# Masking the causal diagonal of the attention maxima: a scan on DVE in place of mask matmuls on TensorE

## The chip, the core and the metric

One core of one Trainium2 chip. The metric is the device time of one execution of the kernel, in microseconds. Engines are named as in the profile: PE (TensorE matmul) and PEld (its weight loads), DVE (VectorE), ACT (ScalarE), POOL (GpSimd), SP (SyncE, the DMA queue).

## The reference

Eight sequences of 1024 tokens with 256 features go through two layers. Each layer is a layer norm, then an attention and a feed-forward part on the normed input, both added to the residual. In layer 0 the attention is causal with 16 heads of 16 features and the feed-forward part routes each token to one of 8 experts. In layer 1 the attention is not masked (its input goes through a log map, its queries are scaled by a metric from a small network) and the feed-forward part is a pair of butterfly networks around a GELU.

What matters here is the causal attention of layer 0:

```python
qkv = encodings @ attn_W + attn_b
qkv = qkv.reshape(b, n, H, 3 * HS).transpose(0, 2, 1, 3)
q, k, v = jnp.split(qkv, 3, axis=-1)
scores = jnp.einsum('bhki,bhqi->bhkq', k, q) / math.sqrt(HS)
mask = jnp.arange(n)[:, None] <= jnp.arange(n)[None, :]
scores = jnp.where(mask, scores, jnp.float32(NEG_INF))
prob = jax.nn.softmax(scores, axis=2)
combined = jnp.einsum('bhkq,bhkl->bhql', prob, v)
```

A query sees the keys up to its own position. The softmax needs the maximum over those keys for each query.

## The kernel before, in words

The work is 16 blocks: each of the 8 sequences once in layer 0 and once in layer 1, in the order 0, 0, then layer 1 and layer 0 in turn, then 1, 1. A block has four groups of four heads (64 groups in all; group n belongs to block n // 4). A group goes through these stages:

- `qk`, `qk_rest`, `stack`: queries and keys, each split in three bf16 parts and stacked by DMA into `qstack` and `kstack` (three slots).
- `max`: for each head j (4), query tile t of 128 (8) and key half of 512 (2), one matmul of queries by keys into one of three PSUM banks `max` (L922), and a DVE reduce over the keys that writes the negated maximum to `maxes` (L1235). In layer 0 a matmul goes only up to the end of the diagonal tile: the widths are 128, 256, 384 and 512. Where it ends at the diagonal (`max_diagonal`, one half for each t, so 8 for each head and 1024 in all), a second matmul adds -1e30 to the forbidden keys of the last 128 columns: `ident_bf` as weights, the triangle `causal` as the moving side (L925).
- `max_join`: DVE takes the minimum of the two halves' negated maxima into `negmax` (L1246). `max_turn`: PE turns it, DVE splits it in three bf16 parts (L1255 to L1261), three DMAs put these as rows under `qstack`. So the score matmul subtracts the maximum by itself.
- `score`: PE computes keys by queries (L890, two banks), ACT takes the exponential into `prob` (L1100); on the diagonal POOL zeroes the forbidden part (L1644). `product`: four matmuls by the values, side by side (L909).
- Around them run the fills (norm turns, projections, experts, metric, feed-forward), all through two PSUM banks `fill`, whose results DVE or ACT evict.

The scores of group n run beside the maxima of group n + 1 and the `qk` of group n + 2. Each engine runs its part of one common order, so an engine that waits holds all that stands behind. `stages()` gives each stream of stages due times (the maxima of the next group are spread over the first 0.88 of a group) and `Desk` merges the streams: a list scheduler that keeps a clock for each engine with assumed costs (`PE_COST`, `parts_of`, `AFTER`) and picks, among the stages that could start, the one due first. A change of a cost therefore moves stages of the whole kernel.

PE waits for a max bank through `dve_max`, three maxima back. Two layer-1 stages use a DVE scratch `junk`: `hy_square` (L1300) and `o_proj` (L1522).

Of the kernel before, what the change touches and what calls it, by code (L numbers as in the profile page):

```python
# [12 lines left out]
BF16 = mybir.dt.bfloat16  # L13
# [4 lines left out]
P = 128  # L18
# [19 lines left out]
SCALE = HS ** -0.5  # L38
NEG = -1.0e30
BIG = 3.0e38  # L40
# [196 lines left out]
def parts_of(kind, args):  # L237

    if kind == "score":
        n, hq, kt, j = args  # L240
        out = [("act", 0.13 + 0.44 * width_of(kind, args))]
        return out + [("pool", 0.66)] if j == QH - 1 and diagonal(n, hq, kt) else out
    if kind == "product":
        return [("act", 0.6)] if args[2] == key_tiles(*args[:2]) - 1 else []
    if kind == "max":
        return [("dve", 0.15 + 0.54 * width_of(kind, args))]
    if kind == "qk":
        return [("act", 0.69)] if layer(args[0]) == 0 else [("act", 0.6), ("dve", 0.7)]
    if kind == "qk_rest":
        return [("dve", 0.74), ("pool", 1.8)] if layer(args[0]) == 0 else [("dve", 0.42), ("pool", 2.95)]  # L250
    if kind == "values":
        return [("dve", 0.7)] if layer_of(args[0]) == 0 else [("act", 0.6)]
    if kind == "o_proj":
        return [("dve", 0.7)] if layer_of(args[0]) == 0 else [("dve", 2.5)]
    return AFTER[kind]
# [143 lines left out]
class Desk:  # L399
# [39 lines left out]
    def put(self, k, t):  # L439
# [3 lines left out]
        if kind in ON_PE:  # L443
            cost = PE_COST.get(kind)
            if cost is None:
                cost = {"score": 0.225, "max": 0.225, "product": 0.95}[kind] * width_of(kind, args)
                cost += 0.06 if kind == "max" and max_diagonal(args[0], args[2], args[3]) else 0.0
            self.clock["pe"] = t = max(self.clock["pe"], t) + cost
            if i == 0 and kind != "product":
                self.banks["fill" if kind in FILLS else kind].append((kind, args))  # L450
# [117 lines left out]
def signals(kind, args):  # L568
# [8 lines left out]
    if kind == "qk_rest":  # L577
        return [("dve_fill", 1) if L == 0 else ("dve_hi", 1), ("pool_rest", 1 if L else 0), ("pool_mid", 1), ("pool_lo", 1)]
    if kind == "values":
        return [("pe_fill", 1), ("dve_fill" if L == 0 else "act_fill", 1)]  # L580
# [8 lines left out]
    "load": [], "store": [], "stack": [], "down_load": [],  # L589
    "max_init": [("dve_init", 1)], "max": [("pe_max", 1), ("dve_max", 1)], "max_join": [("dve_join", 1)],  # L590
    "max_turn": [("pe_fill", 1), ("dve_fill", 1), ("dve_mparts", 3)],
# [24 lines left out]
class Order:  # L616
# [34 lines left out]
    def freed(self, kind, args):  # L651
# [13 lines left out]
        "act_exp", "act_pv", "act_fill", "act_hi", "act_ln", "act_route", "act_gelu", "act_high", "act_warm", "act_ones",  # L665
        "dve_init", "dve_max", "dve_join", "dve_mparts", "dve_fill", "dve_hi", "dve_stats", "dve_var", "dve_norm",
        "dve_clip", "dve_square", "dve_hy", "dve_log", "dve_route", "dve_gate", "dve_rank", "dve_comb", "dve_recip", "dve_o", "dve_out",
# [4 lines left out]
class Chip:  # L672


    def __init__(self, nc, ctx, aps, out):
# [11 lines left out]
        self.fill = [bank(f"fill{i}") for i in range(N_FILL)]  # L687
        self.ident, self.ident_bf = sb("ident", [P, P]), sb("ident_bf", [P, P], BF16)
        self.causal = sb("causal", [P, P], BF16)
        self.power = sb("power", [P, 2, TT])  # L690
# [27 lines left out]
        self.moved = sb("moved", [P, HALF])  # L718
        self.junk = sb("junk", [P, D], BF16)
        self.hid = sb("hid", [P, 4 * HALF])  # L720
        self.metric = sb("metric", [P, 2, T])
        self.turned, self.headsT = sb("turned", [P, HALF]), sb("headsT", [P, HALF])
        self.maxes = [sb(f"maxes{i}", [P, 2, QH, TT]) for i in range(2)]
        self.negmax = sb("negmax", [P, QH * TT])
        self.mrest = sb("mrest", [QH * TT, P])
        self.mpart = sb("mpart", [QH * TT, 3, P], BF16)
# [26 lines left out]
        self.up = self.metric[:, :, :].rearrange("p a b -> p (a b)").rearrange("p (h d) -> p h d", h=HT)  # L753
        self.dbias = self.hid[:, 0:D]

    def hidden(self):
# [110 lines left out]
def tensor_program(pe, c, o):  # L867
# [5 lines left out]
    for at, (kind, args, i, pieces) in enumerate(o.stages):  # L873
# [39 lines left out]
        elif kind == "max":  # L913
# [5 lines left out]
            if n_max >= N_MAX:  # L919
                pe.wait_ge(s["dve_max"], n_max - N_MAX + 1)  # L920
            diag = max_diagonal(n, t, half)
            m = pe.matmul(bank[:, 0:width], c.qstack[slot][0:SROWS, j, t * P:(t + 1) * P],  # L922
                          c.kstack[slot][0:SROWS, j, half * HALF:half * HALF + width], start=True, stop=not diag)
            if diag:
                m = pe.matmul(bank[:, width - P:width], c.ident_bf[:], c.causal[:], start=False, stop=True)  # L925
            m.then_inc(s["pe_max"], 1)
            n_max += 1
# [290 lines left out]
def vector_program(dve, c, o):  # L1218
# [5 lines left out]
    dve.memset(c.pv[:], 0.0).then_inc(s["dve_const"], 1)  # L1224
    n_max = 0
    for at, (kind, args, i, pieces) in enumerate(o.stages):
# [4 lines left out]
        if kind == "max":  # L1231
            n, j, t, half = args
            width = max_width(n, t, half)
            dve.wait_ge(s["pe_max"], n_max + 1)
            dve.tensor_reduce(c.maxes[n % 2][:, half, j, t:t + 1], c.max[n_max % N_MAX][:, 0:width], AX, ALU.max,  # L1235
                              negate=True).then_inc(s["dve_max"], 1)
            n_max += 1
        elif kind == "max_init":
            n, = args
            dve.memset(c.maxes[n % 2][:, 1, :, 0:4], BIG).then_inc(s["dve_init"], 1)  # L1240
        elif kind == "max_join":
            n, = args
            dve.wait_ge(s["dve_max"], o.after("dve_max", "max", n, QH - 1, TT - 1, 1))
            if layer(n) == 0:
                dve.wait_ge(s["dve_init"], o.after("dve_init", "max_init", n))
            dve.tensor_tensor(c.negmax[:].rearrange("p (h t) -> p h t", h=QH), c.maxes[n % 2][:, 0, :, :],  # L1246
                              c.maxes[n % 2][:, 1, :, :], ALU.min).then_inc(s["dve_join"], 1)
        elif kind == "max_turn":
# [45 lines left out]
        elif kind == "hy_square":  # L1294
            bi, t2 = args
            dve.wait_ge(s["dve_clip"], o.after("dve_clip", "hy_clip", bi, t2))
            had = o.before("dve_square", 2, "hy_square", bi, t2)
            for k, t in enumerate((2 * t2, 2 * t2 + 1)):
                dve.wait_ge(s["dve_square"], had + k)
# [203 lines left out]
        elif kind == "o_proj":  # L1503
# [6 lines left out]
            else:  # L1510
                had = o.before("dve_o", 4, "o_proj", bi, t2)
                g2 = pairs(c.moved[:])
                if o.so_far("dve_out", at):
# [96 lines left out]

POOL_CONSTS = 20 + 2 * TT


def gpsimd_program(pool, c, o):
    s = c.sem
    for k, (t, fill_, op) in enumerate(((c.ident, 1.0, ALU.not_equal), (c.ident_bf, 1.0, ALU.not_equal), (c.causal, NEG, ALU.is_ge))):
        pool.memset(t[:], 0.0).then_inc(s["pool_const"], 1)
        pool.wait_ge(s["pool_const"], 2 * k + 1)
        pool.affine_select(out=t[:], in_=t[:], compare_op=op, fill=fill_, base=0, pattern=[[-1, P]],
                           channel_multiplier=1).then_inc(s["pool_const"], 1)  # L1620
    pool.memset(c.ones[:], 1.0).then_inc(s["pool_const"], 1)
    pool.wait_ge(s["pool_const"], 7)
    pool.affine_select(out=c.tri[:], in_=c.ones[:], compare_op=ALU.is_gt, fill=0.0, base=0, pattern=[[1, P]],
# [181 lines left out]
```

## Time and profile before

| | |
|---|---|
| median of 3 runs | 4271.7 us (4270.78 to 4278.07) |
| the profiled execution's own time | 4269.6 us |
| its span, first to last instruction | 4267.8 us |
| mean granted PE clock | 0.972 of full speed |
| instructions | 60113 |
| matmuls of the maxima (L922) | 3584 |
| mask matmuls (L925) | 1024 |
| reduces of the maxima (L1235) | 3584 |

The table's counts are of the whole kernel. The span is measured by the profiler inside the execution, the time around it. PE's busy time counts the length of each matmul up to its modelled end, and matmuls overlap, so a busy PE need not be a PE at its peak. Idle time of an engine is put down to whatever it was waiting for at its end. Stretches are given in us from the start of the span.

### The profile page before, as it was taken

To read this page: it belongs to the slowest core of one execution; us is meant where nothing else is said; L and a number is where in the kernel's file an instruction comes from. 1 tells how busy PE (TensorE), PEld (TensorE's weight loads), DVE (VectorE), ACT (ScalarE), POOL (GpSimd) and SP (SyncE) were. 2 spreads that over 40 slices of the span, in tenths; PEclk is the share of its full clock that TensorE was granted. 3 is DMA by queue.
4 is the path that set the end of the run, shared out by engine and by line. 5 is a ranking of instruction groups with operands and counts; after the bars stand their busy time and mean duration, and the time that the engine had idled before them with its cause. 6 is when DMAs were issued, how large, how long until landed. Compare 5 with 4: busy or idle time off the path is not lost.

```text
span 4267.8 us, 60113 instructions
## 1 busy us (share of the span) xinstructions
PE 3980.9 (93%) x21728; PEld 1869.0 (44%) x21728; DVE 2895.3 (68%) x6182; ACT 2356.8 (55%) x4441; POOL 755.3 (18%) x832
## 2 busy tenths in 40 slices
PE   6898999989999899998999989999899999999997
PEld 3444444335533454444544444444444444544442
DVE  5776477666766658766677657776577765776773
ACT  2565445545556445664556555565455655566665
POOL 2212211213110221102211022111221112110000
PEclk7999999999999999999999999999999999999999
DMA  6344232342222413333232332324223333211210
GB/s 181 71 71 89 56 58 53 64 93 58 44 44 54 90 36 50 52 68 73 45 49 46 66 76 40 51 43 79 67 36 50 64 78 66 32 35 16 36 21 11
DMA packets 159191, 247.00 MB, mean 58 GB/s; under 512 B 32176, under 2 KB 83632, under 8 KB 157616
## 3 DMA queue, kind: packets, MB, share of 16 engines
q1 hardware_dynamic: 152272, 225.60, 28.8%
q0 software_dynamic: 6144, 16.79, 1.4%
q8 instruction: 173, 2.83, 0.3%
q10 hardware_dynamic: 480, 0.79, 0.1%
q14 instruction: 122, 1.00, 0.1%
HBM read 96.01 MB, written 44.83 MB: 33 GB/s over the span
## 4 chain that ended last, share of the span: by engine, by line
PE 70%; DVE 9%; issue 6%; DMA 6%; ACT 4%; POOL 3%; SPq 3%; POOLq 0%; DVEq 0%; ACTq 0%
PE pv L909 16%; PE score L890 14%; PE max L922 11%; DVE maxes L1235 5%; PE fill L1044 4%; PE fill L1034 4%; PE fill L981 4%; PE fill L1010 2%; PE fill L1018 2%; PE fill L1026 2%; PE fill L970 2%; ACT prob L1100 2%; PE fill L943 2%; DMA x_tile<-sorted_x 1%; SPq L813 1%
## 5 line engine op out<-in xcount | busy, mean ns | idle before, releaser
L1100 ACT ACTIVATE prob<-score 128x512 f32<-128x512 f32 (+3 forms) x3584 | 1840.0, 552 | 1317.0 <-PE score L890 1301.8
L1235 DVE TENSOR_REDUCE maxes<-max 128x1 f32<-128x512 f32 (+3 forms) x3584 | 2051.9, 625 | 604.6 <-PE max L922 342.4
L922 PE MATMUL max<-kstack,qstack 96*128 96x512 bf16 (+3 forms) x3584 | 1128.5, 365 | 135.0 <-DVE maxes L1235 117.1
L890 PE MATMUL score<-qstack,kstack 99*128 99x512 bf16 (+3 forms) x3584 | 1182.8, 363 | 47.8 <-ACT prob L1100 39.0
L909 PE MATMUL pv<-prob,values 128*17 128x512 f32 (+3 forms) x7168 | 876.7, 561 | 23.2 <-POOL prob L1644 21.6
L890 PEld LDWEIGHTS score<-qstack,kstack 99*128 99x128 bf16 x3584 | 333.0, 98 | 836.1 <-ACT prob L1100 582.4
L922 PEld LDWEIGHTS max<-kstack,qstack 96*128 96x128 bf16 x3584 | 344.6, 98 | 614.6 <-DVE maxes L1235 344.4
L1644 POOL TENSOR_SCALAR_AFFINE_SELECT prob<-prob 128x512 f32<-128x512 f32 x256 | 164.3, 642 | 1021.4 <-ACT prob L1100 1020.4
L1044 PE MATMUL fill<-wcon,hid 128*128 128x256 f32 x1024 | 263.1, 382 | 5.8 <-ACT hid L1171 5.8
L909 PEld LDWEIGHTS pv<-prob,values 128*17 128x17 f32 x7168 | 119.2, 95 | 336.6 <-issue 253.1
L1034 PE MATMUL fill<-normT,wexp 128*128 128x256 f32 x1024 | 263.3, 380 | 1.0 <-DVE hid L1541 0.4
L1658 POOL TENSOR_SCALAR part<-rest 128x512 bf16<-128x512 f32 x128 | 79.5, 621 | 905.6 <-DVE rest L1480 899.9
L925 PE MATMUL max<-causal,ident_bf 128*128 128x128 bf16 x1024 | 224.9, 225 | 0.0
L1044 PEld LDWEIGHTS fill<-wcon,hid 128*128 128x128 f32 x1024 | 191.0, 191 | 48.2 <-issue 7.1
L1034 PEld LDWEIGHTS fill<-normT,wexp 128*128 128x128 f32 x1024 | 190.3, 189 | 43.2 <-issue 2.0
L1654 POOL TENSOR_TENSOR rest<-rest,part 128x512 f32<-128x512 f32 x64 | 74.2, 1159 | 706.0 <-DVE part L1487 706.0
L1660 POOL TENSOR_TENSOR part<-rest,part 128x512 bf16<-128x512 f32 x128 | 148.4, 1159 | 10.7
L981 PE MATMUL fill<-srcT,w0qk 128*128 128x512 f32 x256 | 139.0, 633 | 1.6 <-ACT srcT L1116 0.8
L970 PE MATMUL fill<-w_tile,xT_tile 128*128 128x256 f32 x480 | 133.2, 402 | 0.2 <-ACT xT_tile L1144 0.2
L925 PEld LDWEIGHTS max<-causal,ident_bf 128*128 128x128 bf16 x1024 | 102.5, 100 | 57.6 <-issue 3.8
L981 PE MATMUL fill<-srcT,w1qk 128*128 128x512 f32 x256 | 126.5, 597 | 0.5 <-DVE acc L1548 0.2
L1018 PE MATMUL fill<-normT,wm 128*128 128x512 f32 x256 | 121.1, 597 | 0.4 <-ACT normT L1116 0.4
(181 smaller groups left out, 3182.8 us busy)
## 6 DMA issues: line engine op xcount, KB each, us to landing
qstack<-part SPq DMA_DIRECT2D x384, 128.0 KB, 6.2
kstack<-part SPq DMA_DIRECT2D x378, 128.0 KB, 6.7
w_tile<-in_expert_w SPq DMA_DIRECT2D x120, 384.0 KB, 3.0
x_tile<-sorted_x SPq DMA_DIRECT2D x120, 128.0 KB, 3.1
sorted_y<-y_tile SPq DMA_DIRECT2D x120, 128.0 KB, 1.7
acc<-in_x SPq DMA_DIRECT2D x8, 1024.0 KB, 5.4
x_scratch<-acc SPq DMA_DIRECT2D x32, 256.0 KB, 2.1
acc<-x_scratch SPq DMA_DIRECT2D x8, 1024.0 KB, 4.8
```

Of the source, the lines that this page charges most:

```text
L890: pe.matmul(c.score[n_score % N_SCORE][:, c0:HALF], c.kstack[slot][0:SROWS + MROWS, j, kt * P:(kt + 1) * P], c.qstack[slot][0:SROWS + MROW ...
L909: m = pe.matmul(c.pv[32 * j:32 * j + VC, c0:HALF], c.values[bi % 2][:, kt, QH * quad + j, :], c.prob[o.rank["score", (n, hq, kt, 3)] // QH ...
L922: m = pe.matmul(bank[:, 0:width], c.qstack[slot][0:SROWS, j, t * P:(t + 1) * P], c.kstack[slot][0:SROWS, j, half * HALF:half * HALF + widt ...
L925: m = pe.matmul(bank[:, width - P:width], c.ident_bf[:], c.causal[:], start=False, stop=True)
L970: m = pe.matmul(bank[:, 0:D], c.xT_tile[:, k, :], c.w_tile[:, k, :], start=(k == 0), stop=(k == KC - 1))
L981: m = pe.matmul(bank[:], c.wqk[L][:, i, quad, :], c.srcT[bi % 2][:, i, half * HALF:(half + 1) * HALF], start=(i == 0), stop=last)
L1018: m = pe.matmul(bank[:], c.wm1[:, i, mt * P:(mt + 1) * P], c.normT[:, i, half * HALF:(half + 1) * HALF], start=(i == 0), stop=last)
L1034: m = pe.matmul(bank[:, i * QUARTER:(i + 1) * QUARTER], c.wexp[:, k, (2 * hp + i) * P:(2 * hp + i + 1) * P], c.normT[:, k, q * QUARTER:(q ...
L1044: m = pe.matmul(bank[:, half * D:(half + 1) * D], c.ffn_hidden()[:, ht, half * P:(half + 1) * P], c.wcon[:, ht, :], start=(ht == 0), stop= ...
L1100: act.activation(c.prob[step_ % 2][:, j, c0:HALF], c.score[n_score % N_SCORE][:, c0:HALF], ACT.Exp, scale=SCALE).then_inc(s["act_exp"], 1)
L1235: dve.tensor_reduce(c.maxes[n % 2][:, half, j, t:t + 1], c.max[n_max % N_MAX][:, 0:width], AX, ALU.max, negate=True).then_inc(s["dve_max"], 1)
L1644: pool.affine_select(out=view, in_=view, compare_op=ALU.is_ge, fill=0.0, base=0, pattern=[[0, QH], [1, P]], channel_multiplier=-1).then_in ...
```

## The change

The mask matmul, `ident_bf` and `causal` go. On the diagonal, the plain reduce covers only the columns ahead of the last 128 (none, if the width is 128). The last 128 columns are read backwards, from the last key to the first, by a `tensor_tensor_scan` on DVE: the carried value is at each key first limited from above by `keep` (-3e38 at a forbidden key, +3e38 at an allowed one), which resets it, and then the maximum with the score is taken. The last output is the maximum over the allowed keys. A scan writes 128 values; the scans of one group write windows of one buffer `scan`, each shifted by one from that before, so that only the last value of each stays. Odd groups use it in the other direction. A scan waits for the scan before it, since their outputs overlap, and `junk` now lies in the middle of `scan`, so the stages that use `junk` and the scans wait for each other. `max_join` of layer 0 joins both halves and then, in a second instruction, the scans' results. `max_init` fills the places that no reduce writes with two memsets. The planner's costs follow: 0.25 us more on DVE for a diagonal, 0.06 us less on PE.

```diff
     if kind == "max":
-        return [("dve", 0.15 + 0.54 * width_of(kind, args))]
+        return [("dve", 0.15 + 0.54 * width_of(kind, args) + (0.25 if max_diagonal(args[0], args[2], args[3]) else 0.0))]
...
                 cost = {"score": 0.225, "max": 0.225, "product": 0.95}[kind] * width_of(kind, args)
-                cost += 0.06 if kind == "max" and max_diagonal(args[0], args[2], args[3]) else 0.0
...
+    if kind == "max_join":
+        return [("dve_join", 1), ("dve_least", 1 if layer(args[0]) == 0 else 0)]
...
-        self.ident, self.ident_bf = sb("ident", [P, P]), sb("ident_bf", [P, P], BF16)
-        self.causal = sb("causal", [P, P], BF16)
+        self.ident = sb("ident", [P, P])
+        self.keep = sb("keep", [P, P], BF16)
...
-        self.junk = sb("junk", [P, D], BF16)
...
+        self.scan = sb("scan", [P, 2 * QH * TT + P])
+        self.junk = self.scan[:, QH * TT:QH * TT + P].bitcast(BF16)
...
+    def scan_out(self, n, k):
+
+        if n % 2:
+            return self.scan[:, k:k + P][:, ::-1]
+        return self.scan[:, 2 * QH * TT - k:2 * QH * TT - k + P]
+
+    def scanned(self, n):
+        return self.scan[:, 0:QH * TT] if n % 2 else self.scan[:, QH * TT + P:][:, ::-1]
...
-            diag = max_diagonal(n, t, half)
-            m = pe.matmul(bank[:, 0:width], c.qstack[slot][0:SROWS, j, t * P:(t + 1) * P],
-                          c.kstack[slot][0:SROWS, j, half * HALF:half * HALF + width], start=True, stop=not diag)
-            if diag:
-                m = pe.matmul(bank[:, width - P:width], c.ident_bf[:], c.causal[:], start=False, stop=True)
-            m.then_inc(s["pe_max"], 1)
+            pe.matmul(bank[:, 0:width], c.qstack[slot][0:SROWS, j, t * P:(t + 1) * P],
+                      c.kstack[slot][0:SROWS, j, half * HALF:half * HALF + width]).then_inc(s["pe_max"], 1)
...
-    n_max = 0
+    n_max, scan_after = 0, {"dve_max": 0, "dve_square": 0, "dve_o": 0}
...
-            dve.tensor_reduce(c.maxes[n % 2][:, half, j, t:t + 1], c.max[n_max % N_MAX][:, 0:width], AX, ALU.max,
-                              negate=True).then_inc(s["dve_max"], 1)
+            diag = max_diagonal(n, t, half)
+            if width > (P if diag else 0):
+                m = dve.tensor_reduce(c.maxes[n % 2][:, half, j, t:t + 1], c.max[n_max % N_MAX][:, 0:width - P if diag else width], AX, ALU.max,
+                                      negate=True)
+            if diag:
+
+                for sem in ("dve_square", "dve_o"):
+                    if o.so_far(sem, at) > scan_after[sem]:
+                        scan_after[sem] = o.so_far(sem, at)
+                        dve.wait_ge(s[sem], scan_after[sem])
+                if scan_after["dve_max"]:
+                    dve.wait_ge(s["dve_max"], scan_after["dve_max"])
+                m = dve.tensor_tensor_scan(c.scan_out(n, j * TT + t), c.keep[:], c.max[n_max % N_MAX][:, width - P:width][:, ::-1],
+                                           -BIG, ALU.min, ALU.max)
+                scan_after["dve_max"] = n_max + 1
+            m.then_inc(s["dve_max"], 1)
...
-            dve.memset(c.maxes[n % 2][:, 1, :, 0:4], BIG).then_inc(s["dve_init"], 1)
+            dve.memset(c.maxes[n % 2][:, 0, :, 0:1], BIG)
+            dve.memset(c.maxes[n % 2][:, 1, :, 0:5], BIG).then_inc(s["dve_init"], 1)
...
-            dve.tensor_tensor(c.negmax[:].rearrange("p (h t) -> p h t", h=QH), c.maxes[n % 2][:, 0, :, :],
-                              c.maxes[n % 2][:, 1, :, :], ALU.min).then_inc(s["dve_join"], 1)
+            if layer(n) == 0:
+                made = o.before("dve_least", 1, "max_join", n)
+                dve.scalar_tensor_tensor(c.negmax[:].rearrange("p (h t) -> p h t", h=QH), c.maxes[n % 2][:, 0, :, :], 1.0,
+                                         c.maxes[n % 2][:, 1, :, :], ALU.mult, ALU.min).then_inc(s["dve_least"], 1)
+                dve.wait_ge(s["dve_least"], made + 1)
+                dve.scalar_tensor_tensor(c.negmax[:], c.scanned(n), -1.0, c.negmax[:],
+                                         ALU.mult, ALU.min).then_inc(s["dve_join"], 1)
+            else:
+                dve.tensor_tensor(c.negmax[:].rearrange("p (h t) -> p h t", h=QH), c.maxes[n % 2][:, 0, :, :],
+                                  c.maxes[n % 2][:, 1, :, :], ALU.min).then_inc(s["dve_join"], 1)
...
             had = o.before("dve_square", 2, "hy_square", bi, t2)
+            dve.wait_ge(s["dve_max"], o.so_far("dve_max", at))
...
                 had = o.before("dve_o", 4, "o_proj", bi, t2)
+                dve.wait_ge(s["dve_max"], o.so_far("dve_max", at))
```

On POOL, the constants `ident_bf` and `causal` (a memset and a select each) give way to `keep` (a memset and a select).

## Rows read from the trace of the kernel before

**Rows 1.** The page, part 1: busy us (share of the span) and instructions of each engine.

```profile
PE 3980.9 (93%) x21728; PEld 1869.0 (44%) x21728; DVE 2895.3 (68%) x6182; ACT 2356.8 (55%) x4441; POOL 755.3 (18%) x832
```

**Rows 2.** The page, part 4: the chain that ended last, by engine, share of the span.

```profile
PE 70%; DVE 9%; issue 6%; DMA 6%; ACT 4%; POOL 3%; SPq 3%; POOLq 0%; DVEq 0%; ACTq 0%
```

**Rows 3.** Windows: length, busy us (count) of PE, PEld, DVE, ACT, POOL, clock, DMA.

```profile
88.30:404.30 316.00, 278.61 (x1718) 128.40 (x1717) 226.63 (x543) 174.53 (x392) 73.48 (x90) 0.92 0.40 73
1847.70:2100.30 252.60, 231.86 (x1323) 111.05 (x1322) 154.38 (x375) 133.82 (x268) 49.56 (x54) 0.97 0.35 70
2100.30:2366.10 265.80, 257.88 (x1388) 119.65 (x1388) 202.95 (x390) 155.43 (x280) 44.49 (x45) 0.99 0.26 44
```

**Rows 4.** Windows of the masks alone (PE, PEld), then of the reduces alone (DVE).

```profile
88.30:404.30 316.00, 46.16 (x206) 21.07 (x205) 0.92 0.40 73
1847.70:2100.30 252.60, 26.51 (x123) 12.12 (x123) 0.97 0.35 70
...
88.30:404.30 316.00, 150.75 (x307) 0.92 0.40 73
1847.70:2100.30 252.60, 96.72 (x195) 0.97 0.35 70
```

**Rows 5.** Groups by line and shape: count, busy us, mean ns, idle us before, releaser.

```profile
L1235 DVE TENSOR_REDUCE maxes<-max 128x1 f32<-128x512 f32 x2816 | 1801.1, 683 | 392.4 <-PE max L922 342.4 <-PE max L925 38.9
...
L925 PE MATMUL max<-causal,ident_bf 128*128 128x128 bf16 x1024 | 224.9, 225 | 0.0
...
L1235 DVE TENSOR_REDUCE maxes<-max 128x1 f32<-128x384 f32 x256 | 140.8, 550 | 102.3 <-PE max L925 102.0
...
L1235 DVE TENSOR_REDUCE maxes<-max 128x1 f32<-128x256 f32 x256 | 106.3, 415 | 18.9 <-PE max L925 18.8
...
L1235 DVE TENSOR_REDUCE maxes<-max 128x1 f32<-128x128 f32 x256 | 72.4, 283 | 91.0 <-PE max L925 90.6
```

**Rows 6.** Timeline of PE, 1924.6 to 1925.6: start us, us, instruction.

```profile
1924.81 0.22 PE L925 MATMUL max<-causal,ident_bf 128*128 128x128 bf16 x1
1924.87 0.38 PE L922 MATMUL max<-kstack,qstack 96*128 96x512 bf16 x1
1925.09 0.22 PE L925 MATMUL max<-causal,ident_bf 128*128 128x128 bf16 x1
1925.14 0.38 PE L890 MATMUL score<-qstack,kstack 99*128 99x512 bf16 x1
```

**Rows 7.** DVE from 1922.7 to 1930.1: timeline (merged), then groups by shape.

```profile
1922.82 7.38 DVE L1235 TENSOR_REDUCE maxes<-max 128x1 f32<-128x384 f32 x15 [1.95 <-PE max L925]
...
L1235 DVE TENSOR_REDUCE maxes<-max 128x1 f32<-128x512 f32 x8 | 5.2, 679 | 0.0
L1235 DVE TENSOR_REDUCE maxes<-max 128x1 f32<-128x384 f32 x3 | 1.7, 553 | 1.9 <-PE max L925 1.9
L1235 DVE TENSOR_REDUCE maxes<-max 128x1 f32<-128x256 f32 x2 | 0.8, 414 | 0.0
L1235 DVE TENSOR_REDUCE maxes<-max 128x1 f32<-128x128 f32 x2 | 0.6, 281 | 0.0
```

**Rows 8.** Waits, 1847.7 to 2100.3: who for whom, us in total, times, longest.

```profile
PEld max L922 <- DVE maxes L1235: 22.6, 29, 8.8
```

**Rows 9.** Waits, 2100.3 to 2366.1 (maxima of layer 1).

```profile
PEld max L922 <- DVE maxes L1235: 17.4, 28, 0.9
```

**Rows 10.** Waits, 88.3 to 404.3 (the start).

```profile
PEld max L922 <- DVE maxes L1235: 35.0, 76, 2.0
```

**Rows 11.** Groups by line: the join, and a DVE instruction that waits for its predecessor.

```profile
L1257 DVE TENSOR_TENSOR mrest<-fill,mpart 32x128 f32<-32x128 f32 x64 | 17.8, 278 | 2.2
...
L1246 DVE TENSOR_TENSOR negmax<-maxes 128x32 f32<-128x32 f32 x64 | 12.4, 194 | 1.2
```

**Rows 12.** Groups by line: the score's weight loads and what they waited for.

```profile
L890 PEld LDWEIGHTS score<-qstack,kstack 99*128 99x128 bf16 x3584 | 333.0, 98 | 836.1 <-ACT prob L1100 582.4 <-issue 126.9 <-DMA qstack<-mpart 0.5
```

**Rows 13.** Timeline, 0 to 16 us: PE's first matmul and what ended its idle time.

```profile
12.58 1.94 PE L933 MATMUL fill<-ident,tok 128*128 128x128 f32 x8 [12.58 <-DVE tok L1285]
```

More of the change, by code:

```diff
@@ L38 @@
 SCALE = HS ** -0.5
-NEG = -1.0e30
 BIG = 3.0e38
@@ L589 @@
     "load": [], "store": [], "stack": [], "down_load": [],
-    "max_init": [("dve_init", 1)], "max": [("pe_max", 1), ("dve_max", 1)], "max_join": [("dve_join", 1)],
+    "max_init": [("dve_init", 1)], "max": [("pe_max", 1), ("dve_max", 1)],
     "max_turn": [("pe_fill", 1), ("dve_fill", 1), ("dve_mparts", 3)],
@@ L665 @@
         "act_exp", "act_pv", "act_fill", "act_hi", "act_ln", "act_route", "act_gelu", "act_high", "act_warm", "act_ones",
-        "dve_init", "dve_max", "dve_join", "dve_mparts", "dve_fill", "dve_hi", "dve_stats", "dve_var", "dve_norm",
+        "dve_init", "dve_max", "dve_join", "dve_least", "dve_mparts", "dve_fill", "dve_hi", "dve_stats", "dve_var", "dve_norm",
         "dve_clip", "dve_square", "dve_hy", "dve_log", "dve_route", "dve_gate", "dve_rank", "dve_comb", "dve_recip", "dve_o", "dve_out",
@@ L1606, in vector_program @@
             dve.tensor_tensor(c.bm1[:], c.bm1[:], c.wm1c[:], ALU.subtract).then_inc(s["dve_bm1"], 1)
-POOL_CONSTS = 20 + 2 * TT
+POOL_CONSTS = 18 + 2 * TT
 def gpsimd_program(pool, c, o):
     s = c.sem
[L1616 to L1620, printed above, removed]
+    pool.memset(c.ident[:], 0.0).then_inc(s["pool_const"], 1)
+    pool.memset(c.keep[:], BIG).then_inc(s["pool_const"], 1)
+    pool.wait_ge(s["pool_const"], 1)
+    pool.affine_select(out=c.ident[:], in_=c.ident[:], compare_op=ALU.not_equal, fill=1.0, base=0, pattern=[[-1, P]],
+                       channel_multiplier=1).then_inc(s["pool_const"], 1)
+    pool.wait_ge(s["pool_const"], 2)
+    pool.affine_select(out=c.keep[:], in_=c.keep[:], compare_op=ALU.is_gt, fill=-BIG, base=1 - P, pattern=[[1, P]],
+                       channel_multiplier=1).then_inc(s["pool_const"], 1)
     pool.memset(c.ones[:], 1.0).then_inc(s["pool_const"], 1)
-    pool.wait_ge(s["pool_const"], 7)
+    pool.wait_ge(s["pool_const"], 5)
     pool.affine_select(out=c.tri[:], in_=c.ones[:], compare_op=ALU.is_gt, fill=0.0, base=0, pattern=[[1, P]],
```

## The prediction

> **What bounds the kernel now.** I read the page's busy shares first [rows 1]: PE is busy 93% of the span, DVE 68%. The chain of work that ended last [rows 2] lies 70% on PE and 9% on DVE. So PE sets the pace, but the change trades PE work for DVE work, and one average over the run cannot settle such a trade. The windows by stage can [rows 3]. The run has three kinds of stretches. At the start (88.3 to 404.3 us) layer-0 maxima meet the one-time weight products: DVE is busy 227 of 316 us (72%). Later, stretches of four heads' groups whose maxima are of layer 0 alternate with stretches whose maxima are of layer 1. Taking one of each: layer 0 (1847.7 to 2100.3) has DVE busy 154 of 253 us (61%) and PE 92%; layer 1 (2100.3 to 2366.1) has DVE busy 203 of 266 us (76%) and PE 97%. The change touches only maxima of layer 0: 206 masks in the start stretch, 123 in each later layer-0 stretch [rows 4], of which there are six (738 masks). The other 80 of 1024 lie before the first score and at the edges of the stretches.
>
> The reader should take two things from this: the extra DVE work falls where DVE is least loaded, except at the start; and a layer-1 stretch shows what a DVE at 76% does to PE.
>
> **What leaves PE.** 1024 mask matmuls, with a mean of 225 ns each and 1024 weight loads. That mean is latency, not cost, since matmuls overlap. In the timeline [rows 6] a mask starts at 1925.09 and the score matmul behind it at 1925.14; the mask before it starts at 1924.81 and the next max at 1924.87. A mask holds PE for 0.05 to 0.06 us, so 1024 x 0.059 = 60 us at most (1.4%), not the 225 us of the group's row [rows 5]. In a layer-0 stretch that is 123 x 0.059 = 7.3 us.
>
> The saving is real only where PE does not stand waiting right behind the mask anyway. In the layer-0 stretch PE's loads for a max wait on DVE 29 times [rows 8] for 195 maxima [rows 4], 15%. So I count 85%: 6.2 us. At the start it is 76 waits [rows 10] for 307 maxima, 25%: 206 x 0.059 x 0.75 = 9.1 us.
>
> **What comes to DVE.** A diagonal reduce of width w becomes a reduce of w - 128 and a scan of 128. For widths 256, 384 and 512 (768 cases) that is one instruction more; for 128 (256 cases) the scan stands in the reduce's place. The reduces take 283, 415, 550 and 683 ns [rows 5], so 133 ns per 128 elements and 150 ns fixed. Instructions that follow each other without a wait overlap: 15 reduces, whose counts times mean durations make 8.48 us, lie in 7.38 us [rows 7], so each of the 14 behind the first hides about 0.08 us.
>
> No scan is in the trace. Below, it can't beat a reduce of the same 128 PSUM elements, 283 ns. Above I take the 384-wide reduce, 550 ns, three slots for each element. A scan has two dependent steps for each element (the smaller of carried value and keep, then the larger with the score), and each needs the result of the element before; I take two slots, the 256-wide reduce, 415 ns. Then an added scan costs 415 - 80 - 133 = 0.20 us and a replacing one 415 - 283 = 0.13 us: 768 x 0.20 + 256 x 0.13 = 188 us. With the low end 768 x 0.07 = 54 us, with the high end 768 x 0.34 + 256 x 0.27 = 330 us.
>
> The Trainium skill ("DVE: opcode table, instruction layouts, handler registers and perf-mode slots", Datapath and trigger behaviour) says that the built-in scan routes its result back through an earlier stage and runs at half throughput. No row of this trace shows it; by that rule DVE gains the 188 us, at full throughput it would be the 54 us.
>
> Smaller DVE additions: each layer-0 join gets a second instruction that waits for the first. A join takes 194 ns [rows 11], and a DVE instruction that waits for its predecessor starts 2.2 us / 64 = 34 ns after its end instead of 80 ns before it [rows 11]: 32 x 0.31 = 10 us. The scan of t = 0 follows the scan of t = 7 directly for three of four heads and waits for it: 96 x 0.115 = 11 us. For the others a reduce lies between, and their wait is long met. The squares of layer 1 (hy_square, o_proj) now wait for the last maximum, at most 64 x 0.115 = 7 us, and a second memset adds 32 x 0.07 = 2 us. All in all DVE gains about 215 us, 0.21 us for each mask (low 85, high 360).
>
> **What of it lies beside other work.** In a layer-0 stretch DVE goes from 154 to 154 + 123 x 0.21 = 180 us, 71%, still under the 76% of a layer-1 stretch. There PE's loads wait on maxima 17.4 us [rows 9]. In the layer-0 stretch they wait 22.6 us [rows 8], but 8.8 us of it is one wait, while DVE stands at the statistics of the next block, whose rows a DMA has yet to bring, so it isn't DVE's load. Without it 13.8 us. Going from 61% to 71% on the line between 13.8 and 17.4 adds 2.4 us. What covers the scans is PE's other work: scores, products and the fill matmuls, which the planner places between maxima, with the scan in its costs; and three max banks. If that cover is gone, as in the run of 15 reduces with PE waiting at its side [rows 7], the whole 0.21 us goes on the time. Net for one stretch: 2.4 - 6.2 = -3.8 us; for six, -23 us.
>
> At the start DVE goes from 227 to 227 + 206 x 0.21 = 270 of 316 us, 85%, above anything layer 1 shows. PE's loads wait on maxima 35 us now [rows 10], 15% of DVE's busy time. For the added part I take twice that, 30%: 43 x 0.3 = +13 us against -9 us. The other 80 masks save at most 80 x 0.059 = 5 us and add 80 x 0.21 = 17 us to DVE, half of it before the first score beside the transfers of the first stacks; at the same 30% that is 5 us, so I cost them at nothing.
>
> The longer join delays the maxima's way into the score stack by 0.3 us for each of 32 groups. What hides it: the planner ends the maxima at 0.88 of a group, and PE's score loads waited 0.5 us in the whole run on that transfer [rows 12]. I cost it at nothing; without the cover it is 10 us. Behind a late maximum on DVE are queued evictions of the fill banks, of which there are two; those are what PE waits for next. The constants (one memset and one select fewer on POOL) come before PE's first matmul at 12.58, but that one waits for DVE's normalised rows [rows 13]: nothing. SP's queue loses and gains nothing.
>
> **Sum.** 4269.6 (the profiled execution; its span is 4267.8) - 23 + 13 - 9 = 4251 us. The runs' median is 2.1 us above the profiled execution, so 4253 us, 0.4% less. A change under 0.2% (8.5 us) cannot be told from none here.
>
> **Rivals.**
> 1. DVE's added time stays hidden, as with a scan at the low end (85 us) or with room in all stretches. For it: DVE idles 39% of a layer-0 stretch. Against it: the start, at 85%. PE's 60 us go nearly whole: -32 to -58 us, 4214 to 4240 us. Chance 0.17.
> 2. The trade is even: a share of 215 us that costs what PE saves (50 us, 60 less the idle part), 23%, and around it. For it: on average PE's waits on maxima in the start stretch are already 15% of DVE's busy time. 4263 to 4280 us. Chance 0.2.
> 3. Slower: DVE becomes the bound in the runs of maxima. One mechanism: where PE issues maxima in a row with no score or fill between, a bank comes free only when DVE has finished three instructions back, and a diagonal now holds it 0.2 us longer. It decides from an exposed share of 23% on. At 40% it is 0.4 x 215 - 50 = +36 us, 4308 us; at the scan's high end (360 us) and 30% it is +58 us, 4330 us. For it: the 15 reduces in 7.38 us and PE waiting on 15 to 25% of maxima; also the planner orders the whole kernel anew by its new costs and can make longer such runs. Against it: layer 1 lives with 76%. The Trainium skill ("VectorE: DVE Perf Modes", Rules for kernel authors) speaks against the change as well: make few DVE instructions, as each pays its fixed part. The trace agrees in kind (150 ns fixed, 80 of it hidden in a row). Chance 0.26.
> 4. The forecast, 4240 to 4263 us: chance 0.37, its own range.
>
> **How the numbers follow.** Faster: forecast and rival 1, less a little of the forecast's upper edge, 0.52. Same: 0.2. Slower: 0.28, rival 3 and the upper edge of rival 2. The range runs from 4218 (most of rival 1) to 4308 (rival 3 at 40% exposure), which leaves out some 0.1 at each end.
>
> **What would show it.** Right: PE busy falls by its 225 us of mask latency while the sum over a layer-0 stretch falls by 2 to 6 us; scans of about 0.41 us; DVE busy near 3110 us; a layer-0 stretch with DVE near 71% and PE's waits on maxima and scans near 16 us plus the long one; the start stretch longer by up to 8 us; layer-1 stretches unchanged. Wrong: scans of 0.28 or 0.55 us; waits of PE on DVE in layer-0 stretches that grow by more than 6 us each, or runs of maxima longer than 15; a new order whose fill stages fall behind, which would show in stretches without a single mask.

## The result and the profile after

The changed kernel takes 4376.9 us (median of 4 runs, 4374.3 to 4381.7), the kernel before 4273.3 us on the same chip: a ratio of 1.024 (95% interval 1.0225 to 1.026), 104 us slower. The forecast was 4253 us with a range up to 4308.

The page of the kernel after, part 1, busy us and share of the span for each engine; it answers to [rows 1]:

```profile
PE 4010.5 (92%) x20704; PEld 1822.9 (42%) x20704; DVE 3076.1 (70%) x7014; ACT 2358.8 (54%) x4441; POOL 756.7 (17%) x830
```

The groups of the maxima by line and shape, which answer to [rows 5, 11]:

```profile
L1253 DVE TENSOR_TENSOR_SCAN scan<-keep,max 128x128 f32<-128x128 bf16 x1024 | 420.5, 411 | 66.4 <-PE max L931 57.0 <-DVE scan L1253 0.5 <-DVE zsum L1557 0.4
...
L1243 DVE TENSOR_REDUCE maxes<-max 128x1 f32<-128x256 f32 x256 | 105.2, 411 | 36.9 <-PE max L931 36.3
...
L1243 DVE TENSOR_REDUCE maxes<-max 128x1 f32<-128x128 f32 x256 | 70.5, 276 | 32.8 <-PE max L931 32.1
...
L1272 DVE SCALAR_TENSOR_TENSOR negmax<-scan,negmax 128x32 f32<-128x32 f32 x32 | 13.4, 418 | 1.1
```

Engine by engine, the work is near what was forecast. A scan of 128 takes 411 ns, as long as a reduce of 256. DVE is busy 3076.1 - 2895.3 = 181 us longer, where I had 215. But PE, which lost 1024 matmuls, is busy 30 us longer (4010.5 against 3980.9), and the span grew by 109 us. So most of the loss is not in what the engines do, but in when they do it, and at which clock.

Windows of the kernel after by stage (columns as in [rows 3]): the start (groups 0 to 5), groups 27 to 30 (maxima of layer 0), groups 31 to 34 (maxima of layer 1), group 41 alone, groups 47 to 50:

```profile
99.40:439.70 340.30, 276.29 (x1481) 115.35 (x1479) 251.37 (x683) 172.94 (x389) 71.58 (x87) 0.86 0.35 67
1911.30:2164.60 253.30, 230.89 (x1193) 105.10 (x1194) 174.89 (x474) 134.48 (x269) 50.07 (x55) 0.95 0.35 70
2164.60:2438.80 274.20, 263.87 (x1381) 119.14 (x1380) 205.38 (x395) 155.60 (x278) 44.26 (x45) 0.96 0.26 42
2818.50:2922.20 103.70, 88.34 (x428) 43.82 (x427) 65.37 (x148) 44.85 (x77) 17.66 (x14) 0.88 0.20 41
3236.60:3501.40 264.80, 258.25 (x1384) 119.30 (x1383) 203.76 (x393) 155.94 (x280) 44.48 (x45) 0.99 0.27 44
```

Group 41 and groups 47 to 50 in the kernel before:

```profile
2745.90:2821.30 75.40, 73.27 (x399) 35.45 (x398) 55.47 (x122) 40.17 (x74) 15.99 (x13) 0.98 0.24 43
...
3131.50:3397.30 265.80, 257.86 (x1387) 119.65 (x1387) 202.91 (x390) 155.41 (x280) 44.49 (x45) 0.99 0.26 44
```

The 109 us of the span arise in a few places. By the first score of a group, the changed kernel is 11 us behind at group 0 (99.4 against 88.3), 41 us at group 8, 71 at group 16, 60 at group 26, 73 at group 34, 101 at group 42 and 109 at the end. The start stretch takes 340.3 us instead of 316.0 [rows 3]. The layer-0 stretch is nearly as long as before, 253.3 against 252.6 us, with DVE at 175 of 253 us. The layer-1 stretch behind it, in which not one instruction was changed, takes 274.2 instead of 265.8 us. Group 41, also without a diagonal, takes 103.7 instead of 75.4 us. And some cycles later a layer-1 stretch takes 264.8 us, less than before. No scan stands in these stretches, so what they lose points to the other order of the stages; e2_new_order below tests it.

PE's waits for maxima in the layer-0 stretch of the kernel after (1911.3 to 2164.6), which answer to [rows 8]; columns are us in total, times, longest:

```profile
PEld max L931 <- DVE maxes L1243: 14.7, 16, 8.5
PEld max L931 <- DVE scan L1253: 13.0, 27, 0.9
```

The same at the start (99.4 to 439.7), which answers to [rows 10]:

```profile
PEld max L931 <- DVE scan L1253: 34.2, 62, 3.2
PEld max L931 <- DVE maxes L1243: 20.7, 36, 2.1
```

In the layer-0 stretch the waits for maxima and scans are 27.7 us against 22.6; without the one long wait 19.2 against 13.8, so +5.4 us, where I had +2.4. At the start they are 54.9 against 35.0: +20 us, where I had +13.

What happens in group 41 is seen in the timeline of the kernel after (start us, us, instruction; the issue of the transfer on SP's queue, then DVE and PE from 2819 to 2836, then a second wait of PE):

```profile
2816.90 0.39 SPq L841 DMA_DIRECT2D acc<-in_x  x1
...
2820.26 0.38 PE L931 MATMUL max<-kstack,qstack 96*128 96x512 bf16 x1
2820.48 1.03 PE L1040 MATMUL fill<-normT,wexp 128*128 128x256 f32 x4
...
2825.08 2.71 DVE L1296 BATCH_NORM_STATS2 stats<-acc 128x6 f32<-128x256 f32 x8 [6.96 <-DMA acc<-in_x]
...
2828.44 1.21 PE L931 MATMUL max<-kstack,qstack 96*128 96x512 bf16 x2 [5.42 <-DVE maxes L1243]
...
2829.44 1.91 PE L1040 MATMUL fill<-normT,wexp 128*128 128x256 f32 x4
...
2831.14 0.63 PE L931 MATMUL max<-kstack,qstack 96*128 96x512 bf16 x1
2831.57 0.94 PE L995 MATMUL fill<-ident,headsT 128*128 128x128 f32 x4
...
2915.86 0.66 PE L970 MATMUL fill<-ident,x_tile 128*128 128x128 f32 x2 [5.95 <-DMA x_tile<-sorted_x]
```

DVE stands 7 us at the statistics of the next block, whose rows have not landed: their transfer was issued at 2816.9, about 1 us before DVE came to them. In the kernel before it was issued at 2716.4 and the first statistic ran at 2729.6, with no such wait. The maxima behind the statistics are held, and PE behind these for 5.4 us. Later in the group PE waits 6 us for the tokens of an expert tile. Then comes the second part of the loss: before the gap a max of 512 columns is followed after 0.22 us (2820.26 to 2820.48), after the gap one is followed after 0.43 us (2831.14 to 2831.57), and four matmuls of 256 columns take 1.91 instead of 1.03 us. That is the lower of PE's two clock levels, 1.2 instead of 2.4 GHz, after PE had stood still: the granted clock is 1.00 from 2818 to 2823 and 0.50 from 2828 to 2832. Over the whole group it is 0.88; in the kernel before it was 0.98. Not all of the 28 us is lost, though: the group now holds 428 matmuls where it had 399. Nor is a wait for rows of the next block new. The kernel before has one of 7.8 to 8.6 us on PE in six of its groups (13, 21, 29, 37, 45 and 53); the changed kernel has shorter ones or none in most of these, the new one in group 41, and one of 15.4 us in group 45.

Over the whole run the mean granted clock fell from 0.972 to 0.951. At two levels, 1 and 0.5, that is (1 - 0.972) x 2 = 5.6% of the span at the lower one before, 239 us, and 9.8%, 429 us, after. The Trainium skill ("TensorE: Matmul & The Clock Gate", Part 1: The HAM clock gate) says that the array's clock is gated to half its rate once PE has stood idle; the trace agrees, with the 0.22 and 0.43 us above.

To follow this through the experiments I split each profile in two numbers. *Slots* are the times for which a matmul keeps the next one off at full clock: for each line and width the shortest tenth of the start-to-start times, times the count (0.059 us for a mask, 0.216 us for a max of 512; four products side by side count as one). *The rest* is PE's span less the slots: waits, and the time added by the lower clock. The last column is the slots of the matmuls that ran at the lower clock, where a slot takes twice as long: so it is also the most that this clock can add. Slots and rest are of the profiled execution and leave out some 20 us before PE's first matmul and after its last; the median need not be their sum.

| kernel | median us | slots | rest | at the lower clock |
|---|---|---|---|---|
| before | 4273 | 3525 | 722 | 84 |
| after | 4377 | 3467 | 890 | 150 |
| e1_old_order | 4302 | 3466 | 813 | 115 |
| e2_new_order | 4376 | 3527 | 841 | 152 |
| e3_no_mask | 4256 | 3467 | 771 | 110 |
| e4_both | 4322 | 3527 | 786 | 119 |
| e8_before_tuned | 4240 | 3527 | 696 | 96 |
| e11_after_best | 4236 | 3465 | 743 | 109 |

PE's work fell by 58 us, as forecast. The rest grew by 168 us, up to 66 of it by the clock. Counted in the same way by length, the largest part of the 168 us, 88 us, is in short waits of 0.15 to 1 us (777 in place of 550); waits of over 3 us make 26 us, and 58 us are left to the clock when no matmul is charged with more than it was late.

### The profile page after: what moved, and what is told of

The parts are those of the page before. It is cut to its first block and busy times, and to the rows that moved or that the text cites. A ratio compares the mean times of both kernels' runs of the same rounds, so it can differ in the third digit from the quotient of the medians.

```text
span 4376.9 us, 59176 instructions
## 1 busy us (share of the span) xinstructions
PE 4010.5 (92%) x20704; PEld 1822.9 (42%) x20704; DVE 3076.1 (70%) x7014; ACT 2358.8 (54%) x4441; POOL 756.7 (17%) x830
## 5 line engine op out<-in xcount | busy, mean ns | idle before, releaser
L1243 DVE TENSOR_REDUCE maxes<-max 128x1 f32<-128x512 f32 (+3 forms) x3328 | 1931.2, 618 | 525.3 <-PE max L931 513.9
L919 PE MATMUL pv<-prob,values 128*17 128x512 f32 (+3 forms) x7168 | 887.7, 568 | 37.7 <-POOL prob L1678 36.1
L1253 DVE TENSOR_TENSOR_SCAN scan<-keep,max 128x128 f32<-128x128 bf16 x1024 | 420.5, 411 | 66.4 <-PE max L931 57.0
L1678 POOL TENSOR_SCALAR_AFFINE_SELECT prob<-prob 128x512 f32<-128x512 f32 x256 | 167.1, 653 | 999.6 <-ACT prob L1106 999.0
L1692 POOL TENSOR_SCALAR part<-rest 128x512 bf16<-128x512 f32 x128 | 79.5, 621 | 942.1 <-DVE rest L1510 936.4
L1688 POOL TENSOR_TENSOR rest<-rest,part 128x512 f32<-128x512 f32 x64 | 74.3, 1161 | 746.5 <-DVE part L1517 746.5
L1032 PE MATMUL fill<-hid,wm 128*128 128x512 f32 x256 | 115.0, 595 | 0.6 <-ACT hid L1165 0.6
```

The source lines that it names most:

```text
L919: m = pe.matmul(c.pv[32 * j:32 * j + VC, c0:HALF], c.values[bi % 2][:, kt, QH * quad + j, :], c.prob[o.rank["score", (n, hq, kt, 3)] // QH ...
L1032: m = pe.matmul(bank[:], c.wm2[:, i, pair, :], c.hidden()[:, i, :], start=(i == 0), stop=last)
L1243: m = dve.tensor_reduce(c.maxes[n % 2][:, half, j, t:t + 1], c.max[n_max % N_MAX][:, 0:width - P if diag else width], AX, ALU.max, negate= ...
L1253: m = dve.tensor_tensor_scan(c.scan_out(n, j * TT + t), c.keep[:], c.max[n_max % N_MAX][:, width - P:width][:, ::-1], -BIG, ALU.min, ALU.max)
L1678: pool.affine_select(out=view, in_=view, compare_op=ALU.is_ge, fill=0.0, base=0, pattern=[[0, QH], [1, P]], channel_multiplier=-1).then_in ...
```

## The experiments

All were timed in several rounds against the kernel before on the same chip, in four groups (1 to 4, 5 to 7, 8 to 11, 12 to 15). Ratios are to the kernel before, with the 95% interval.

**e1_old_order.** The changed kernel with the two planner costs set back.

```diff
-        return [("dve", 0.15 + 0.54 * width_of(kind, args) + (0.25 if max_diagonal(...) else 0.0))]
+        return [("dve", 0.15 + 0.54 * width_of(kind, args))]
...
+                cost += 0.06 if kind == "max" and max_diagonal(args[0], args[2], args[3]) else 0.0
```

> The changed kernel with the planner's old costs, so that its stages stand in the order of the kernel before; all else as changed. If the loss comes from the new order (theory A), it runs near the kernel before: 4250 to 4285 us. If it comes from the scan's time on DVE alone, whatever the order (theory B), it runs as slow as the changed kernel or slower, 4370 to 4400 us, since the planner no longer makes room for the scans. In between, the difference to 4273 is the scan's share and the rest the order's.

4302.1 us, ratio 1.006 (1.004 to 1.008). The scan in the old order costs 28 us; the new order costs the other 76 of the 104. What grew here are the short waits, by 70 us; the waits of over 3 us shrank by 16.

**e2_new_order.** The reverse: the kernel before with the changed kernel's planner costs. Mask matmuls and plain reduces as before.

> The kernel before with the planner's new costs alone: mask matmuls on PE, plain reduces on DVE, stages in the changed kernel's order. Theory A (order): 4350 to 4380 us, as slow as the changed kernel. Theory B (the scan's time): 4260 to 4290 us, as before.

4376.1 us, ratio 1.023 (1.022 to 1.025). The whole loss, without one scan. The orders' effects do not add up: 28 and 102 make 130, not 104; in the bad order the trade of scan for mask costs nothing. Of the 119 us by which the rest grew, 60 are the clock's and 25 lie in waits of over 3 us, 26 in the short ones. Its group 41 shows the same hole as the changed kernel's:

```profile
2816.70:2923.80 107.10, 89.52 (x428) 43.28 (x427) 65.33 (x148) 44.85 (x77) 17.64 (x14) 0.86 0.19 40
```

**e3_no_mask.** The kernel before without the mask matmuls. The diagonal tile is not masked in the maxima.

```diff
-            if diag:
-                m = pe.matmul(bank[:, width - P:width], c.ident_bf[:], c.causal[:], start=False, stop=True)
```

> The kernel before, in its own order, with the 1024 mask matmuls left out and nothing in their place: the maxima take in the forbidden keys of the diagonal tile. It tells what PE's side of the trade is worth: 60 us of PE's slots at most, so 4213 us if PE alone bounds; I counted 50, 4223 us. If PE idles behind them anyway it stays at 4260 to 4273 us.

4255.6 us, ratio 0.995 (0.994 to 0.9965). PE is rid of 58 us of slots and the run of 19 us. The rest grows by 49 us in the profiled execution (9 us shorter than that of before, where the medians differ by 19): where a mask went, PE waits for the same bank or the same exponential a little longer (in the whole run its loads wait 612 us for exponentials, 582 before, and 367 us for maxima, 344 before), and 26 us more of its work falls at the lower clock. The sum had counted 46 us.

**e4_both.** As e1_old_order, with one more matmul of the mask's size ahead of each diagonal max, into columns that the max matmul overwrites.

```diff
+            if max_diagonal(n, t, half):
+                pe.matmul(bank[:, width - P:width], c.tri[:], c.ones[:], start=True, stop=True)
             pe.matmul(bank[:, 0:width], c.qstack[slot][0:SROWS, j, t * P:(t + 1) * P],
```

> The changed kernel in the old order, and ahead of each diagonal max one more matmul of the mask's size (128 by 128 bf16, 128 columns) into columns that the max matmul then overwrites. PE does the work of before and DVE that of after: against the kernel before it is the scan's price alone, against e1_old_order the mask matmul's. Theory B: 4400 to 4440 us, and above e1_old_order by what e3_no_mask saves. By my forecast's terms (30% of DVE's added time at the start, 10% later) it would be 4300 us.

4322.4 us, ratio 1.010 (1.008 to 1.012). Against the kernel before it is the scan's price alone: 48 us of 181 us that DVE works longer, 27%. PE's loads for maxima and for the added matmul wait 415 us for DVE, where those of the kernel before wait 344. Against e1_old_order the mask matmul is worth 20 us, as in e3_no_mask. So the trade itself is +48 - 20 = +28 us.

**e5_dve_cost and e6_pe_cost.** The kernel before with one of the two new costs each: 0.25 us more on DVE, or 0.06 us less on PE.

> The kernel before with one of the two new planner costs: 0.25 us more on DVE for a diagonal maximum. If the planner loses the time by making room for scans (theory A1), this alone gives most of the 100 us: 4350 to 4380 us. If both new costs only shuffle a sensitive order at random (theory A2), it can lie anywhere from 4260 to 4380 us.

> The kernel before with the other new planner cost alone: no 0.06 us on PE for the mask matmul, which is still there. Theory A1: 4265 to 4285 us, as before. Theory A2: anything up to 4350 us.

4396.3 us, ratio 1.028 (1.026 to 1.0295), and 4280.4 us, ratio 1.001 (0.9998 to 1.002). The cost on DVE alone carries the loss.

**e7_cost_022.** The changed kernel with 0.22 for 0.25 in the planner.

```diff
-(0.25 if max_diagonal(args[0], args[2], args[3]) else 0.0)
+(0.22 if max_diagonal(args[0], args[2], args[3]) else 0.0)
```

> The changed kernel with 0.22 us instead of 0.25 us in the planner for a diagonal on DVE, a difference of 3% in one cost. Theory A1: 4360 to 4380 us, since the room made for scans hardly changes. Theory A2 (the order is sensitive): it moves by 20 us or more, 4310 to 4355 us or above 4400.

4308.9 us, ratio 1.008 (1.006 to 1.010). A surcharge 12% smaller (0.03 us, which is 3 to 6% of the whole cost of a diagonal maximum) makes the run some 70 us shorter (32 us above its own runs of the kernel before, where the changed kernel is 104 above). So it is not simply the room made for scans that costs time: the order is sensitive.

**e8_before_tuned, e9_after_tuned, e10_after_old_tuned.** Four settings of the planner are changed in the same way in the kernel before, in the changed kernel, and in the changed kernel with the old costs.

```diff
-    TO_PE, TO_REST, SLACK, BACKLOG, LATE, EARLY = 0.35, 0.2, 0.05, 0.3, 0.12, 0.15
+    TO_PE, TO_REST, SLACK, BACKLOG, LATE, EARLY = 0.35, 0.2, 0.05, 0.59, 0.11, 0.15
...
-M_END, Q_END, UP_END, DOWN_END = 0.88, 0.35, 4.5, 4.0
+M_END, Q_END, UP_END, DOWN_END = 0.826, 0.35, 4.5, 3.93
```

> The kernel before with four of the planner's settings changed: maxima due by 0.826 of a group instead of 0.88, the down chain by 3.93 groups instead of 4, backlog 0.59 instead of 0.3, late 0.11 instead of 0.12. Engine work is the same. If the settings of before were the best for its costs it is slower than 4273; if they can be bettered, 4215 to 4260 us.

> The changed kernel with the same four planner settings as e8_before_tuned. If the changed kernel is slow because settings chosen for the old costs were kept (theory A2), it comes down to within 30 us of e8_before_tuned. If telling the planner of 0.25 us more on DVE costs time under any settings (theory A1), it stays 70 to 110 us above e8_before_tuned.

> The changed kernel's engine work with the planner's old costs and the same four settings, so in the order of e8_before_tuned. The scan's own price was 28 us in the old order; if it holds in this order it is 20 to 40 us above e8_before_tuned, and the rest of e9_after_tuned's distance is the planner's.

4239.9 us (ratio 0.991, 0.989 to 0.993), 4318.3 us (1.009, 1.007 to 1.011) and 4251.2 us (0.995, 0.993 to 0.997). In one common order the trade costs 11 us here, less than the 28 of e1_old_order, and the planner's new costs 67 us more. These settings suit the old costs and not the new.

**e11_after_best.** The changed kernel with its new costs and settings of its own: `M_END` 0.88, `Q_END` 0.561, `UP_END` 4.07, `DOWN_END` 6.24, `BACKLOG` 0.56.

> The changed kernel with its own new costs and settings sought for them: the stacks due by 0.561 of a group instead of 0.35, the up chain by 4.07 instead of 4.5, the down chain by 6.24 instead of 4, backlog 0.56 instead of 0.3. Theory A2: 4270 to 4310 us. Theory A1: 4320 us or more.

4235.8 us (4230 to 4238), ratio 0.991 (0.989 to 0.993): 141 us below the changed kernel with the same work on each engine. Its windows (start, groups 27 to 30, groups 31 to 34):

```profile
99.60:434.60 335.00, 281.81 (x1517) 119.00 (x1518) 256.16 (x687) 173.65 (x391) 70.60 (x87) 0.85 0.37 71
1837.70:2085.90 248.20, 232.09 (x1204) 105.89 (x1203) 176.25 (x474) 133.86 (x267) 49.70 (x54) 0.96 0.37 72
2085.90:2344.00 258.10, 255.18 (x1380) 117.95 (x1378) 203.83 (x393) 155.83 (x280) 44.47 (x45) 0.99 0.27 45
```

The layer-0 stretch, with all its scans, is 4.4 us shorter than before [rows 3], the layer-1 stretch 7.7 us. Only the start is still 19 us longer. It ties with e8_before_tuned: both beat the kernel before by 0.9%, with and without scans.

**e12_start_old and e13_start_new.** The changed kernel with the planner's 0.25 us only for groups 8 and later, or only for groups 0 to 7.

```diff
-(0.25 if max_diagonal(args[0], args[2], args[3]) else 0.0)
+(0.25 if args[0] >= 8 and max_diagonal(args[0], args[2], args[3]) else 0.0)
```

> The changed kernel with the planner's 0.25 us on DVE only for groups 8 and later; for the first eight it assumes the old cost, so the start is ordered as before. The changed kernel has lost 41 us by the end of group 7 and 68 us after it. If the loss stays where it arose, 4325 to 4345 us: the start's part is gone and the later part stays. If the later part is a late effect of the start, 4300 us or less.

> The reverse: 0.25 us only for groups 0 to 7, the old cost later. If the parts stay where they arose, 4315 to 4345 us (the start's 41 us and the scan's own price in the old order, 15 us or so later). If all follows from the start, 4370 us.

4354.2 us (ratio 1.0175, 1.016 to 1.019) and 4333.6 us (1.013, 1.011 to 1.0145). That is 77 and 56 us above the kernel before on the same chip. Less the 28 of e1_old_order it leaves 49 us for the later part and 28 for the start, 77 in all, against 76 for both together. So there are two losses, each on its own, the later one the larger. Their sizes are rough, since the trade's 28 us do not hold in every order (nothing in that of e2_new_order, 11 us in that of e10_after_old_tuned).

**e14_split_tuned.** A try from this: no extra cost for groups 0 to 7, 0.15 us later, other settings.

> A try to beat all: the changed kernel's engine work, in the planner no extra cost for diagonals of groups 0 to 7 and 0.15 us later, maxima due by 0.841 of a group, up chain by 4.49, slack 0, backlog 0.41. With the start of the old order (789 us up to group 10) and cycles like those of the settled changed kernel (516 to 520 us for eight groups): 4205 to 4240 us.

4343.7 us, ratio 1.015 (1.014 to 1.017): a miss by 100 us. I added the start of one order to the cycles of another; other settings with the new costs at group 8 made a third order. The start itself came out longer (435.6 us for groups 0 to 6, before 374.4).

**e15_few_scans.** As e1_old_order, with scans only where they stand in for a reduce (256 of 1024). The other diagonals are not masked in the maxima.

```diff
-            diag = max_diagonal(n, t, half)
+            diag = max_diagonal(n, t, half) and width == P
```

> As e1_old_order, but only the 256 diagonals of width 128 are scanned; the other 768 are reduced in full width and not masked at all. It lies between e3_no_mask (4256 us) and e1_old_order (4302 us). If the scan's price follows DVE's added time (0.13 us for each that stands in for a reduce, 34 us of 188), it is 4256 + 0.18 x 46 = 4264 us. If the scans' waits for each other and for the squares cost most, it is 4275 us or more, since they stand here too.

4262.1 us, ratio 0.997 (0.995 to 0.998). Against the kernel before on its own chip it is 16 us faster, e3_no_mask 19 us faster, e1_old_order 28 us slower: of the 46 us between these two, 3 come with the 256 scans and 43 with the other 768. These are the added instructions, but they also carry 138 of the 170 us of DVE time that lie between the two kernels, so count and time are not told apart. What scans cost by waiting for each other is not tested here, since no scan follows another directly (69 do in e1_old_order).

## Why the prediction was wrong, step by step

- **Mask's slot on PE, 0.059 us, 60 us in all: right.** Slots fell by 58 us.
- **The scan takes the time of a 256-wide reduce, 415 ns: right.** 411 ns.
- **DVE gains 215 us: 34 too much.** It is 181 us busy. The scans take 420 us and the reduces lose 185, where I had 425 and 175. The waits that I priced at 18 us are there in the main, though too short for the page to list: 77 scans follow another directly (I had 96) and start 0.103 us after its end, where others start 0.083 us before it. That is 14 us, 8 of them idle and so not in the 181.
- **The mask's saving is real but for 15 to 25%: mis-sized.** 46 us in the sum (37 + 9), 19 to 20 measured (e3_no_mask, e4_both). I took PE's waits as they stood. They are not fixed: remove work in front of a wait and the wait grows. The sign that I named for it, PE's busy time down by the 225 us of mask latency, could not come either, since masks overlap with the matmuls around them: in e3_no_mask, without a mask or a scan, it fell by 29 us.
- **What the cover costs, 2.4 us a stretch and 13 us at the start: mis-sized.** 27 us in the sum, 48 measured (e4_both), 27% of DVE's added time. The line between two stretches with different work said 10%; at rival 3's breakeven of 23% the sign had already turned. With both terms right the sum is 48 - 20 = +28 us, 0.6% slower.
- **Other work as cover, "which the planner places between maxima, with the scan in its costs": the step that failed.** I put the new order at nothing in the sum and gave it half a sentence in rival 3. The order alone costs 102 us in the kernel before (e2_new_order) and 76 us on top of the trade (e1_old_order). "Layer-1 stretches unchanged" was the sign that I named for it, and they changed by +8 and, in group 41, +28 us.
- **The clock was not in the sum.** PE's long waits, as the 5.4 us in group 41, are followed by work at half the clock. Up to 66 of the 168 us of the rest come from that. The windows before showed it (0.92 at the start, 0.97 in layer-0 stretches against 0.99).
- **Rival 3, slower because a diagonal holds its bank longer: right in sign, and not the main cause.** Its mechanism fits the 48 us of e4_both and the longer waits of PE's loads for DVE there. Rival 1 fell. The Trainium skill's rule to make few DVE instructions ("VectorE: DVE Perf Modes", Rules for kernel authors) agrees in sign: 43 of 46 us came with the 768 added ones (e15_few_scans), which also bring most of the DVE time. The Trainium skill's rule on the scan's half throughput ("DVE: opcode table, instruction layouts, handler registers and perf-mode slots", Datapath and trigger behaviour) agrees with the 411 ns, equal to the 411 ns of a 256-wide reduce.

What stays open is why the planner's order with 0.25 us is so much worse than with 0.22. The runs show that it is the cost on DVE, that a start part and a later part add up, and what the holes look like; a rule that would have told a good cost from a bad one they don't show. That the clock causes up to 66 us, as counted from the trace, was not tested by an experiment of its own.

## What to carry to other kernels

When a change also changes the costs from which a planner orders the stages, it is two changes: run the new code in the old order and the old code in the new order before the new instructions are blamed, and seek the settings anew before the change is judged (141 us lay there, against 28 for the trade itself). Work taken off the busiest engine in front of its waits was worth a third of its slots here (20 of 58 us), not the three quarters that I counted. Count each gap of several us on PE twice: once as the wait, and once as the lower clock behind it.

## What the runs showed of the hardware that I had not expected

- A scan over 128 PSUM elements, read backwards, takes 382 to 422 ns wherever it stands, 411 on average. A reduce of 128 takes 276 ns and one of 256 takes 411, so an element of the scan costs as much as two of the reduce.
- The second instruction of the join, 32 elements, has a mean of 418 ns, while its first takes 185 ns. 17 of its 32 executions take 0.19 us. In each of the 15 others (0.54 to 1.15 us) an instruction of POOL (L1692, L1688 or L1678) had started 0.04 to 0.14 us before, and this one ends 34 to 48 ns after POOL's: it stood until POOL was done. Over the short ones POOL had nothing running from before but powers of a small tile (L1740). In e1_old_order 7 of the 32 are long, each ending 38 or 39 ns after such an instruction of POOL.
- The time at the lower clock does not follow the amount of work on PE: e8_before_tuned has the kernel before's granted clock (0.971) with 35 us less time, and e1_old_order falls to 0.961 with 1.7% less work on PE (3466 against 3525 us of slots).
